# Flamingo block on one core: the order of the beginning, and who copies the first key tails

**Profile.** The page is one execution under the profiler, slowest core; times in us unless marked ns, Lnnn a source line. Parts: engine busy times, 40 slices in busy tenths (PEclk is TensorE's granted clock), DMA queues, the critical chain, the costliest instruction groups (busy, mean ns, idle before and its releaser), DMA issues.

```text
span 1392.6 us, 28127 instructions
## 1 busy us (share of the span) xinstructions
PE 1353.0 (97%) x9484; PEld 993.8 (71%) x9484; DVE 1038.6 (75%) x1938; ACT 779.7 (56%) x1457; POOL 596.5 (43%) x797
## 2 busy tenths in 40 slices
PE   5999999999999999999999999999999999999998
PEld 4766676777767677677777767677776777767677
DVE  6767778686776868778686876868777786877764
ACT  6654736457374655737466374655637465473633
POOL 5523435253443534435253443525345353443434
PEclk9899999999999999999999999999999999999999
DMA  9421111212021121101212111121102212111011
GB/s 299 140 76 46 40 37 60 67 53 67 19 72 45 53 75 53 50 25 64 64 53 75 34 49 45 60 67 53 58 22 66 57 53 75 53 43 32 31 47 39
DMA packets 99179, 84.07 MB, mean 60 GB/s; under 512 B 49488, under 2 KB 64336, under 8 KB 99152
## 3 DMA queue, kind: packets, MB, share of 16 engines
q1 hardware_dynamic: 99152, 83.72, 19.8%
HBM read 57.75 MB, written 20.71 MB: 56 GB/s over the span
## 4 chain that ended last, share of the span: by engine, by line
PE 81%; ACT 7%; DVE 7%; issue 2%; DMA 1%; SPq 1%; ACTq 0%; DVEq 0%
PE g_bank L1264 46%; PE g_bank L1424 7%; PE o_bank L1371 7%; PE s_bank L1345 4%; PE d_bank L1377 4%; ACT s_bank L712 3%; PE s_bank L1321 3%; ACT pq L711 3%; PE s_bank L1355 2%; PE d_bank L1270 2%; DVE buf L905 2%; PE o_bank L1270 1%; DVE o_bank L1049 1%; DVE d_bank L1049 1%; PE s_bank L1270 1%
## 5 line engine op out<-in xcount | busy, mean ns | idle before, releaser
L982 DVE TENSOR_TENSOR pq<-s_bank,pq 128x512 f16<-128x512 f32 x320 | 220.2, 689 | 70.0 <-ACT s_bank L712 69.5
L978 DVE TENSOR_REDUCE mm<-s_bank 128x3 f32<-128x462 f32 (+1 forms) x384 | 198.7, 577 | 94.2 <-PE s_bank L1321 94.2
L711 ACT ACTIVATE pq<-s_bank 128x512 f16<-128x512 f32 x320 | 192.3, 601 | 93.1 <-PE s_bank L1349 92.9
L1264 PE MATMUL g_bank<-xnT,WqT 128*128 128x512 f32 x756 | 198.4, 409 | 0.0
L712 ACT ACTIVATE s_bank<-s_bank 128x512 f32<-128x512 f32 x320 | 194.7, 608 | 0.0
L1424 PE MATMUL g_bank<-buf,WkT 128*128 128x512 f32 x720 | 188.7, 408 | 5.6 <-DVE buf L905 4.2
L1264 PE MATMUL g_bank<-WoT,buf 128*128 128x512 f32 x768 | 193.5, 401 | 0.0
L1264 PE MATMUL g_bank<-WrT,buf 128*128 128x512 f32 x744 | 184.1, 396 | 0.0
L511 POOL TENSOR_TENSOR buf<-place,buf 128x512 fp32r<-128x512 f32 x64 | 82.7, 1293 | 235.0 <-ACT buf L617 235.0
L1264 PE MATMUL g_bank<-WvT,buf 128*128 128x512 f32 x708 | 174.5, 395 | 0.0
L1264 PEld LDWEIGHTS g_bank<-WrT,buf 128*128 128x128 f32 x744 | 137.3, 188 | 39.5 <-issue 10.8
(11 more groups left out here) (166 smaller groups left out, 2122.8 us busy)
## 6 DMA issues: line engine op xcount, KB each, us to landing
xa<-in_x SPq DMA_DIRECT2D x64, 256.0 KB, 3.5
x<-in_x SPq DMA_DIRECT2D x64, 256.0 KB, 2.8
out<-x SPq DMA_DIRECT2D x48, 256.0 KB, 2.0
place<-x SPq DMA_DIRECT2D x16, 256.0 KB, 2.4
out<-place SPq DMA_DIRECT2D x16, 256.0 KB, 2.0
k_all<-k_scratch SPq DMA_DIRECT2D x15, 256.0 KB, 2.9
k_low<-k_scratch SPq DMA_DIRECT2D x15, 256.0 KB, 3.0
v_main<-v_scratch SPq DMA_DIRECT2D x15, 256.0 KB, 2.8
```

Source lines behind the costliest of these rows:

```text
L711: nc.scalar.activation(pq[:, n, HI, :], bank[:, :], ACT.Exp, scale=SCALE).then_inc(p_hi, 1)
L978: nc.vector.reduce_max(maxima, scores, AX.X).then_inc(reduced, 1)
L982: nc.vector.tensor_tensor(pq[:, n, LO, :], score_bank[5 * g + n][:, :], pq[:, n, HI, :], ALU.subtract).then_inc(p_lo, 1)
L1264: ins = nc.tensor.matmul(dst, stationary(s, c), moving(m, c), start=(c, n) == (0, 0), stop=(c, n) == (chunks - 1, len(PRODUCTS) - 1))
```

**Old kernel.**

| | before |
|---|---|
| time, median of 3 runs | 1393.03 us (1392.62 to 1393.97) |
| the profiled execution: its time, its span | 1394.31 us, 1392.6 us |
| busy in the span: PE, DVE, ACT, POOL | 97%, 75%, 56%, 43% |
| PE busy of 10 us: 10 to 20, 20 to 30, 30 to 40, 40 to 50, 50 to 60 us | 8.05, 7.83, 7.21, 9.03, 9.38 |
| granted TensorE clock in the same stretches | 1.00, 0.83, 0.66, 1.00, 0.83 |
| DMA share in the same stretches | 0.96, 0.93, 0.59, 0.55, 0.45 |

**Computes.**

```python
x = x + tanh(g_xattn) * xattn(layernorm(x), ctx_1024, Wq, Wk, Wv, Wo)
x = x + tanh(g_ffn)   * ffn(layernorm(x), W_r, W_k, W_v, mu_r, mu_k)

def xattn(query, context, Wq, Wk, Wv, Wo):
    Q, K, V = query @ Wq.T, context @ Wk.T, context @ Wv.T    # 16 heads of 32
    scores = einsum('bqhd,bkhd->bhqk', Q, K) / sqrt(32)
    return einsum('bhqk,bkhd->bqhd', softmax(scores), V) @ Wo.T

def ffn(x, W_r, W_k, W_v, mu_r, mu_k):
    x_prev = x shifted by one token, zero first
    xr = mu_r * x + (1 - mu_r) * x_prev
    xk = mu_k * x + (1 - mu_k) * x_prev
    return sigmoid(xr @ W_r) * (square(relu(xk @ W_k)) @ W_v)

# x (4, 2048, 512), ctx_1024 (4, 154, 512), weights (512, 512), all float32
```

**Change tried.** Weight loads of `W_k`, `W_v` and `W_r` are issued before the two stores of the first keys instead of after them. Five small DMAs that set `k_tail` and the last columns of `k_all` for the first block are replaced by five copies on GpSimd, each waiting for the one before, counted by a new semaphore `first_tails`. ScalarE's order of high weight parts and query splits is another, and `kv_high(G)` comes ahead of `ctx_high(1)`. VectorE makes its low weight parts one after each maxima reduction, and those of `W_v` behind the first reductions of block 1. On TensorE the last two rounds of block 0's maxima come inside the two value products, before their last chunk, not behind them.

```diff
@@ -144,6 +144,7 @@
         k_stored, v_stored = sem("k_stored"), sem("v_stored")
         later_stored = [sem(f"later_stored{n}") for n in range(7)]
         k_loaded, v_loaded = sem("k_loaded"), sem("v_loaded")
+        first_tails = sem("first_tails")
         x1_kept = sem("x1_kept")
         xa_loaded = [sem(f"xa_loaded{t}") for t in range(TT)]
         x1_loaded = [sem(f"x1_loaded{t}") for t in range(TT)]
@@ -206,7 +207,8 @@
         MIX_END = [s_bank[2], o_bank]
         X2_END = [o_bank, d_bank, d_bank, d_bank]
         Q_BANK = [g_bank[n] for n in (1, 0, 1, 0)]
-        K_LOADS, V_LOADS = 7, 5
+
+        K_LOADS, V_LOADS, FIRST_TAILS = 7, 5, 5
 
         early = ((Wk, buf1, buf1_loaded), (Wq, WqT, WqT_loaded), (Wv, buf2, buf2_loaded))
         late = ((Wo, WoT, WoT_loaded), (W_k, WkT2, WkT2_loaded), (W_v, WvT2, WvT2_loaded), (W_r, WrT, WrT_loaded))
@@ -282,14 +284,9 @@
 
                 sp.wait_ge(kv_hi, G)
                 sp.wait_ge(kv_lo, G)
-                sp.wait_ge(consts_ready, 1)
                 made = first_keys.bitcast(F32)
                 sp.dma_start(k_all[:, :, 0:P].bitcast(F32), made[:, HI, :, P:2 * P]).then_inc(k_loaded, 16)
-                sp.dma_start(k_all[:, :, P:S].bitcast(F32), made[:, HI, :, OVER:TAIL]).then_inc(k_loaded, 16)
                 sp.dma_start(k_low[:, :, :].bitcast(F32), made[:, LO, :, P:2 * P]).then_inc(k_loaded, 16)
-                for j in range(4):
-                    rows = slice(DH * j, DH * j + DH)
-                    sp.dma_start(k_tail[rows, :, :, j, :].bitcast(F32), made[rows, :, :, 0:TAIL]).then_inc(k_loaded, 16)
 
             def store_first_keys():
                 sp.dma_start(kt_scratch, first_keys[:, :, :, 0:P].bitcast(F32)).then_inc(k_stored, 16)
@@ -368,10 +365,10 @@
             for u in units(3):
                 load_weight(u, late_loaded[0])
             load_first_keys()
-            store_first_keys()
             for n in (4, 5, 6):
                 for u in units(n):
                     load_weight(u, late_loaded[n - 3])
+            store_first_keys()
             sp.wait_ge(q_done, G)
             load_ctx(1)
 
@@ -396,7 +393,8 @@
                     load_first_values()
                     store_first_values()
                     sp.wait_ge(k_stored, 32)
-                    sp.wait_ge(k_loaded, 16 * K_LOADS)
+                    sp.wait_ge(k_loaded, 16 * (K_LOADS - FIRST_TAILS))
+                    sp.wait_ge(first_tails, FIRST_TAILS)
                     for t in range(TT):
                         load_x1(i, t)
                     for n in range(7):
@@ -537,6 +535,18 @@
 
             for t in range(TT):
                 norm(0, 0, t)
+            pool.wait_ge(kv_hi, G)
+            pool.wait_ge(kv_lo, G)
+            pool.wait_ge(consts_ready, 1)
+            pool.wait_ge(norm_ready[0], TT)
+            made = first_keys.bitcast(F32)
+            for j in range(4):
+                rows = slice(DH * j, DH * j + DH)
+                nc.gpsimd.tensor_copy(k_tail[rows, :, :, j, :], made[rows, :, :, 0:TAIL]).then_inc(first_tails, 1)
+
+                pool.wait_ge(first_tails, j + 1)
+            nc.gpsimd.tensor_copy(k_all[:, :, P:S], made[:, HI, :, OVER:TAIL]).then_inc(first_tails, 1)
+            pool.wait_ge(first_tails, FIRST_TAILS)
             weight_low(units(2))
             q_low(0, 0)
             q_low(0, 1)
@@ -756,18 +766,24 @@
             nc.scalar.activation(gate_tanh[:, 0:2], gate[:, 0:2], ACT.Tanh).then_inc(gates_ready, 1)
             for u in units(2):
                 weight_high(u)
-            late_highs = [u for n in (3, 4, 5, 6) for u in units(n)]
-            for u in late_highs[:2]:
-                weight_high(u)
-            for g in range(G):
-                q_split(0, g, False)
-                for u in late_highs[3 * g + 2:3 * g + 5]:
+            def weight_highs(some):
+                for u in some:
                     weight_high(u)
+
+            weight_highs(units(3)[:2])
+            q_split(0, 0, False)
+            weight_highs(units(3)[2:])
+            q_split(0, 1, False)
+            weight_highs(units(4))
+            q_split(0, 2, False)
+            weight_highs(units(5)[:3])
+            q_split(0, 3, False)
+            weight_highs(units(5)[3:])
+            kv_high(G)
             ctx_high(1)
-            kv_high(G)
-            for u in late_highs[3 * G + 2:]:
-                weight_high(u)
+            weight_highs(units(6)[:2])
             kv_high(G + 1)
+            weight_highs(units(6)[2:])
 
             def step(i, ffn, pre):
                 if ffn:
@@ -1078,14 +1094,9 @@
             dve.wait_ge(dve_small, 3)
             dve.wait_ge(consts_ready, 1)
             dve.wait_ge(small_loaded, 64)
-            weight_low(units(3)[:2])
-            reduce_max(0, 0)
-            weight_low(units(3)[2:])
-            reduce_max(0, 1)
-            reduce_max(0, 2)
-            weight_low(units(5)[:1])
-            reduce_max(0, 3)
-            weight_low(units(5)[1:3])
+            for r in range(4):
+                reduce_max(0, r)
+                weight_low(units(3)[r:r + 1])
 
             def step(i, ffn, pre):
                 reduce_max(i, 4)
@@ -1096,7 +1107,6 @@
                 reduce_max(i, 5)
                 if not ffn:
                     kv_low_part(G + 1)
-                    weight_low(units(5)[3:])
                 if ffn:
                     xr_low(i - 1, 0)
                     mix_r(i - 1, 1)
@@ -1150,7 +1160,11 @@
                 if not pre:
                     return
                 reduce_max(i + 1, 0)
+                if not ffn:
+                    weight_low(units(5)[:2])
                 reduce_max(i + 1, 1)
+                if not ffn:
+                    weight_low(units(5)[2:])
                 reduce_max(i + 1, 2)
                 residual(i, 0)
                 reduce_max(i + 1, 3, (0, 1))
@@ -1276,7 +1290,7 @@
             def rows(j):
                 return slice(DH * j, DH * j + DH)
 
-            def keys_or_values(u):
+            def keys_or_values(u, before=None):
 
                 item, kind, n = KV[u]
                 if u == 0:
@@ -1294,7 +1308,8 @@
                     product(kv_product(u), lambda s, c: buf1[:, s, c, cols(n)], lambda m, c: ctx_parts[item][:, m, c, 0:P * TILES[item]], C,
                             (lambda c: pe.wait_ge(w_lo, c + 1)) if u == 0 else None).then_inc(kv_done, 1)
                 else:
-                    product(kv_product(u), lambda s, c: ctx_parts[item][:, s, c, cols(n)], lambda m, c: buf2[:, m, c, :], C).then_inc(kv_done, 1)
+                    product(kv_product(u), lambda s, c: ctx_parts[item][:, s, c, cols(n)], lambda m, c: buf2[:, m, c, :], C,
+                            before).then_inc(kv_done, 1)
 
             for u in range(G):
                 keys_or_values(u)
@@ -1310,7 +1325,9 @@
             def maxima(i, r):
 
                 if r == 0:
-                    pe.wait_ge(k_loaded, 16 * K_LOADS * (i + 1))
+                    pe.wait_ge(k_loaded, 16 * K_LOADS * (i + 1) - 16 * FIRST_TAILS)
+                    if isinstance(i, int) and i == 0:
+                        pe.wait_ge(first_tails, FIRST_TAILS)
                     later(pe, p_lo, i * SCORE_UNITS)
                     pe.wait_ge(xT_lo, (i + 1) * TT)
                 else:
@@ -1469,8 +1486,7 @@
             query(0, 2, False, at(1, lambda: maxima(0, 1)))
             query(0, 3, False, at(1, lambda: maxima(0, 2)))
             maxima(0, 3)
-            keys_or_values(G)
-            maxima(0, 4)
+            keys_or_values(G, at(3, lambda: maxima(0, 4)))
 
             def step(i, ffn, pre):
                 if ffn:
@@ -1478,8 +1494,7 @@
                     maxima(i, 5)
                     ffn_k(i - 1, (2,), before=at(2, lambda: maxima_transposed(i)))
                 else:
-                    keys_or_values(G + 1)
-                    maxima(i, 5)
+                    keys_or_values(G + 1, at(3, lambda: maxima(i, 5)))
                     maxima_transposed(i)
                 head_scores(i, 0)
                 if ffn:
@@ -1533,7 +1548,7 @@
                 values(i, 3, pre)
 
                 if not ffn:
-                    pe.wait_ge(w_lo, 4 * C)
+                    pe.wait_ge(w_lo, 3 * C)
                     pe.wait_ge(w_lo_pool, 3 * C)
                     pe.wait_ge(kv_lo, KV_UNITS)
                 if pre:
@@ -1558,6 +1573,8 @@
                     x2_transposed(i, 3)
                     if ffn:
                         ffn_v(i - 1, 3)
+                    else:
+                        pe.wait_ge(w_lo, 4 * C)
                     maxima(i + 1, 4)
 
             step(0, False, True)
```

**Predicted.** TensorE, 97% busy, bounds the kernel; the change acts on its first 50 us. 1.3 + 3.3 + 1.0 + 4.2 - 1.0 - 0.2 = 8.6 us gained, giving 1384.8 us, range 1382.5 to 1389.5.

**Outcome.** Change in run time: -0.38%.

| | before | after |
|---|---|---|
| time, median | 1393.77 us (7 runs) | 1389.47 us (7 runs) |
| range of the undisturbed runs | 1391.76 to 1394.55 us | 1386.51 to 1390.67 us |
| ratio, with 95% interval | | 0.9962 (0.9952 to 0.9972) |
| profiled execution: its time, its span | 1394.31, 1392.6 us | 1387.71, 1386.0 us |
| granted clock, mean of the span | 0.994 | 0.997 |

One run after had a mean clock of 0.753 for its whole length; it counts in the median over 7, which is 1388.59 us without it, and in nothing else here. The change is faster: 0.38% by the ratio, 5.3 us of 1393.8 (3.9 to 6.7 by the interval). The forecast was 1384.8 us with a range of 1382.5 to 1389.5, so the median came out 4.7 us above the likeliest case, at the range's upper edge.

What follows compares the result with a forecast made beforehand.

Steps and rivals of the forecast that it cites:

- 1.3 + 3.3 + 1.0 us of waits: First 50 us, TensorE: waits for key tails, the second query's high part and the transposes of the maxima shrink or go.
- 4.2 us of clock: Behind the two longer waits: twelve-matmul products back at full clock give 1.6 + 2.2, the maxima between them 0.4.
- 1.0 back for a late copy of the turned maxima: ScalarE still has last-weight high parts when maxima are turned; their copy and the exponentials come about 1 us late.
- 0.2 for contention: GpSimd's copies run beside VectorE's last query weight parts; 0.2 us allowed as a loss.
- the shift of everything behind as a whole: After the first 50 us: later stages follow TensorE, so the whole 8.6 us gain stays.
- an alternative in which the clock dips anyway: Granted clock dips despite the removed waits, leaving a gain of 4 to 5 us; no separate chance given.
- The feared costs: Slow GpSimd copies delay the value weight's low parts and VectorE; second block stalls, 1394 us; chance of slower 0.02.
- microseconds each: GpSimd's narrow copies of the key tails each take microseconds, part of the case giving 1394 us; slower 0.02.
- all in slack: VectorE's weight parts moved behind the second block's maxima fall into slack; no loss entered in the sum.

**Why the forecast held at the beginning and fell short at the end.**

**What made the kernel faster.** Between the first query product and the first scores TensorE waited three times, for key tails brought by small DMAs (1.68 us), for a query that ScalarE could not split because a weight part whose load had not landed stood ahead of it in its list (3.29 us), and for the last maxima (1.49 us); two products of 3.0 us took 4.62 and 5.30 us because the granted clock was at its lower level, 1.2 GHz, behind the first two waits. After the change these waits are 0.21, 0 and 0.19 us and the products take 3.00 and 3.02 us. From the first query product to the first values the kernel needs 31.12 us instead of 40.16. That is the main cause of the measured gain of 5.3 us (ratio 0.9962, interval 0.9952 to 0.9972); where the rest of the 9 us went is told below.

**What each part is worth**, in the same distance, from the first query product to the first values of block 0:

| kernel | distance, us | step | ratio of the whole time to before |
|---|---|---|---|
| before | 40.16 | | |
| ScalarE's new order alone | 35.27 | -4.9 | 0.9967 |
| all of the change but GpSimd's copies | 34.12 | -1.15 | 0.9969 |
| the whole change | 31.12 | -3.0 | 0.9962, again 0.9965 |

The whole times do not tell the last three apart (the intervals reach 0.0010 to 0.0013 to either side). One reason is seen in the profiles: at the end of block 0, 24 matmuls take 7.20 us with the new order alone and 8.4 to 8.5 us in the two kernels below it.

**The forecast of the beginning was right in sum, not in every term.** It said 1.3 + 3.3 + 1.0 us of waits, 4.2 us of clock, 1.0 back for a late copy of the turned maxima and 0.2 for contention: 8.6 us. Measured were 8.33 us at the first values, and 9.04 counted from the first query product. By terms: the waits gave 1.47 + 3.29 + 1.30; the two products 1.62 + 2.28, and the maxima between them 0.36 (0.93 to 0.57). Against that stand 0.47 us of wait for the copy (1.0 forecast) and 0.56 us for maxima inside a value product, which was not in the sum. Nor was a third slow product: behind the third wait twelve matmuls of 384 columns took 3.81 us before and take 2.35 after. Little of this 1.46 us reached the values, as TensorE now waits 0.94 us for the exponentials there: from the first exponential to the first values it was 6.67 us before and is 6.24 after. The terms named add up to 9.8 us of gain; the difference to 9.04 lies in short gaps and overlaps of the rows.

**These terms could be added only because all parts were done together.** With the kernel before left as it was and TensorE kept busy with useless matmuls in the two waits, the first slow product fell from 4.62 to 3.02 us, but behind 2.88 us of fillers TensorE still stood 3.07 us idle until the weight had landed, and the ratio was 0.999 (0.9982 to 0.9999). Time saved ahead of that load was worth nothing while ScalarE's list held the query behind it.

**The low clock was the waits' own.** The rival was contention with the DMAs (share 0.93 there) and with writes of weight parts. The first product, with the wait ahead of it filled, took 3.02 us at a DMA share of 0.89 in the same stretch, and after the change both products take 3.0 us, with a DMA share of 1.04 from 20 to 30 us and, beside the second, ScalarE writing four parts of `W_k`. So neither is what slowed them. The Trainium skill, page "TensorE: Matmul & The Clock Gate", Part 1, says that the throttled state is the default and that activity releases it. The trace agrees: with the first wait filled the granted clock was 1.00 from 20 to 30 us instead of 0.83. Not every such wait is followed by the lower clock, though: with ScalarE's new order alone, a wait of 1.62 us ahead of the third maxima was followed by matmuls at full clock.

**The step that failed is the shift of everything behind as a whole.** The forecast took 8.6 us at the end of the kernel too; the ratio says 5.3. In the two profiles the lead was 8.33 us at the first values (9.04 by the distance, less 0.71 us by which the first query product started later), 8.02 ahead of the first feed-forward product at the end of block 0, 6.81 behind its 24 matmuls, and 6.6 at the end of the span. Most of this loss is in one place. Behind two waits of 1.33 and 1.49 us, which are the same before and after, the clock stayed at its lower level for 6.8 us instead of 3.4 (granted clock 0.76 and 0.90 over two stretches of 10 us, before 1.00 and 0.83), and the 24 matmuls take 8.53 us instead of 7.32: 1.2 us. The other 1.3 us, between 6.6 in this pair of profiles and 5.3 by all runs, lie in the spread from run to run. The forecast had an alternative in which the clock dips anyway and 4 to 5 us are left; that size came nearer, but the dip was at the end of block 0 and not in the beginning.

That the loss there is the clock's was shown by filling: with ten useless matmuls put into these two waits of the changed kernel, the clock stayed at 1.00, the 24 matmuls took 5.86 us, and the kernel took 1385.13 us beside 1388.40 for the changed kernel on the same chip. These 3.3 us are not all a loss of the change: the kernel before pays 1.5 of the 2.7 us between 8.53 and 5.86 as well. That the filled kernel comes within 0.4 us of the forecast 1384.8 is therefore chance.

Of the 4.7 us by which the median lies above the forecast, 3.3 are gain that did not come. The rest is in the figures compared: before has a median of 1393.77 us over its seven runs and not 1393.03 (0.7), the median of 1389.47 lies 1.0 above what the ratio gives, and 8.6 us off 1393.03 is 1384.4, where the forecast says 1384.8.

**Why the same waits cost more after the change stays open.** It is no chance of one run: in the four profiles of the changed kernel and its variants without fillers there, the 24 matmuls behind these waits took 8.41 to 8.66 us, in the three of the kernel before and its variants 7.20 to 7.36. Nor is it the time at which the waits come alone: with ScalarE's new order alone they come 3.3 us earlier than before, and the 24 matmuls take 7.20 us. What else the runs show is that the clock does not follow the waits alone. Behind the same waits of 1.16, 0.37 and 0.28 us near 82 us, one profile has twelve matmuls of the values at 0.83 us and another, of a kernel that differs by one step long past, at 1.47. The runs of one program spread with their mean clock: the changed kernel took 1386.51 us at 0.998, 1387.71 at 0.997 and 1390.67 at 0.995. The same page and part of the Trainium skill says that the gate's phase isn't tied to the kernel's start, so that one kernel shows different numbers of slow matmuls from run to run; these runs agree, with a spread of 3 to 4 us of 1388.

**The feared costs were small.** VectorE's two low parts of `W_q` took 1.48 us beside GpSimd's copies and 1.28 before. GpSimd's copies took 2.45 us for four of 32x256 and 0.27 for the last, far from microseconds each. The low parts of `W_v`, moved behind the maxima of block 1, were not all in slack, as the forecast had it: one round of maxima waited 0.25 us for VectorE, which they had kept busy, and the lead fell by 0.3 us there (8.32 to 8.02). The Trainium skill, "GPSIMD Engine Reference", section 1 (Specifications), says that GpSimd shares its SBUF interfaces with VectorE and meets it where VectorE has two SBUF inputs. The 1.48 us, for an operation with two such inputs, agrees; with the copies taken out of the changed kernel it is 1.28 us again.

**What is not shown.** The maxima inside the value products, the earlier loads and VectorE's order were not timed one by one; together they are the 1.15 us between the second and third row of the table. With the first part of `W_k` put back ahead of the second query, the changed kernel lost nothing (1388.29 us; 31.34 us by the distance above): it had landed at 25.48 us. The order and the early landing each take that wait away, which one gets the credit depends on what is done first.

**What to carry to other kernels.**

Before adding up waits along one engine, ask which of them ends on something with a time of its own, such as a load: all that is saved ahead of it is lost until that wait is moved or passed by. In an in-order list, put what the bottleneck engine waits for ahead of work whose input is still on its way, and leave tiny rearrangements of data that is already in SBUF to an idle engine. And count a wait of TensorE at more than its length, as the matmuls behind it may run at half clock (here 1.6 us lost after 1.68 us of wait, though nothing after one of 1.62 us in another variant), but don't promise that gain to the end of the kernel: look at the granted clock behind the waits further on, and fill those behind which it is low.

**What the runs showed of the hardware that was not expected.**

- Waits of 1.33 and 1.49 us with 0.57 us of matmuls between them left TensorE's clock at its lower level for 3.4 us in one program and 6.8 us in another; ten matmuls that compute nothing, put into these waits, kept it at full speed and made the changed kernel 3.3 us faster (1388.40 to 1385.13 us).
- Waits of nearly the same length ended differently: behind 1.68 us twelve matmuls took 4.62 us instead of 3.0, behind 1.62 us in a variant of the same kernel the clock was at its full level.
- In these kernels the start of the first query product differs by up to 1.0 us between profiles (19.07 to 20.06 us), 0.3 us of it in two profiles of one program; distances within the kernel agree to 0.03 us between those two. A change worth a microsecond is better read as a distance than as a time from the span's start.
